# The shared expert's down product inside the last steps of a mixture-of-experts loop

## What was changed

The four down products go to one bank, 6, one in each of the steps 4 to 7 of the last group of sixteen items, behind the other work of the step; each from the second on first waits for the addition of the tile before. VectorE's four additions stand at the end of its steps 5 to 8 of that group. Behind the items TensorE's two waits for items and its four products go, and it waits for the four additions instead.

```diff
+            def ending(q):
+                return isinstance(q, int) and q == E // GROUP - 1
...
-            SH_BANK = (2, 3, 4, 5)
+            SH_BANK, SH_STEP = 6, 4
...
                     def add_shared(t):
                         vec.wait_ge(sh_out, t + 1)
-                        nc.vector.scalar_tensor_tensor(out=xt[:, t], in0=bank[:, SH_BANK[t]], scalar=sgate[:, t:t + 1],
+                        nc.vector.scalar_tensor_tensor(out=xt[:, t], in0=bank[:, SH_BANK], scalar=sgate[:, t:t + 1],
                                                        in1=xt[:, t], op0=ALU.mult, op1=ALU.add).then_inc(sh_added, 1)
...
                         if first(q) and 4 <= m < 4 + TOP + 2:
                             weight_part(m - 4)
+                        if ending(q) and SH_STEP < m <= SH_STEP + NT:
+                            add_shared(m - SH_STEP - 1)
 
                     groups(vec, step)
                     vec.wait_ge(w_step, WEIGHTS)
-                    for t in range(NT):
-                        add_shared(t)
...
                     def shared_down(t):
                         pe.wait_ge(sh_hid, 1)
-                        nc.tensor.matmul(bank[:, SH_BANK[t]], shid[:, t * P:(t + 1) * P], down_w(wsh_sb),
+                        at_least(pe, sh_added, t)
+                        nc.tensor.matmul(bank[:, SH_BANK], shid[:, t * P:(t + 1) * P], down_w(wsh_sb),
                                          start=True, stop=True).then_inc(sh_out, 1)
...
                         if exists(q, m + 5):
                             index_item(q, m + 5)
+                        if ending(q) and SH_STEP <= m < SH_STEP + NT:
+                            shared_down(m - SH_STEP)
 
                     groups(pe, step)
-                    pe.wait_ge(hid_ready, 3 * PIPED)
-                    shared_down(0)
-                    shared_down(1)
-                    pe.wait_ge(eo_ready, PIPED)
-                    shared_down(2)
-                    shared_down(3)
+                    pe.wait_ge(sh_added, NT)
                     pe.wait_ge(sT_ready, PIPED)
```

## The program it belongs to

```python
shared = jnp.dot(silu(jnp.dot(h, shared_gate_w.T)) * jnp.dot(h, shared_up_w.T), shared_down_w.T)
shared = sigmoid(jnp.dot(h, shared_expert_gate_w.T)) * shared
...
def body(acc, xs):
    wgu, wd, w_e = xs
    g, u = jnp.split(jnp.dot(h, wgu.T), 2, axis=-1)
    eo = jnp.dot(silu(g) * u, wd.T)
    return (acc + eo * w_e[:, None], None)
expert_out, _ = lax.scan(body, jnp.zeros_like(h), (gate_up_proj, down_proj, comb.T))
return (expert_out + shared).reshape(b, s, h_dim)
```

## Where the time went without the edit

| | before |
|---|---|
| time, median of 3 runs | 401.09 us (399.31 to 404.9) |
| profiled execution, its time | 402.13 us |
| profiled execution, span | 400.4 us |
| granted TensorE clock, mean share | 0.986 |
| TensorE (PE) busy | 358.9 us, 90% |
| VectorE (DVE) busy | 221.2 us, 55% |
| ScalarE (ACT) busy | 182.9 us, 46% |
| GpSimd (POOL) busy | 173.3 us, 43% |

### One profiled run, no edit

One profiled execution on the slowest core, in us unless ns is written; L12 is line 12 of the kernel. 1 busy time (PEld: TensorE's weight loads), 2 busy tenths in 40 slices (PEclk: granted clock), 3 DMA queues, 4 the chain that ended last, 5 costly groups with the idle time before them and its releaser, 6 DMA issues.

```text
span 400.4 us, 9273 instructions
## 1 busy us (share of the span) xinstructions
PE 358.9 (90%) x2995; PEld 275.5 (69%) x2996; DVE 221.2 (55%) x598; ACT 182.9 (46%) x364; POOL 173.3 (43%) x191
## 2 busy tenths in 40 slices
PE   2369686989998998999899999999999999999966
PEld 2266363334547565799789989898999899999522
DVE  3602232201568466669877656655666666664575
ACT  9304045111434417366455655555555566667200
POOL 0767750040000001467656665666566556665300
PEclk9969999999999999999999999999999999999999
DMA  6888656259970940289999999999989862226896
GB/s 232 277 305 242 192 173 203 92 173 416 419 240 3 387 165 28 67 270 316 323 323 335 328 329 311 320 307 323 302 305 320 292 240 82 79 71 194 284 399 225
DMA packets 34990, 99.02 MB, mean 247 GB/s; under 512 B 9449, under 2 KB 9577, under 8 KB 34810
## 3 DMA queue, kind: packets, MB, share of 16 engines
q1 hardware_dynamic: 21978, 77.47, 56.0%
q0 software_dynamic: 12960, 20.89, 15.8%
HBM read 97.61 MB, written 17.01 MB: 286 GB/s over the span
## 4 chain that ended last, share of the span: by engine, by line
PE 24%; DMA 16%; issue 10%; POOL 7%; DVE 3%; ACT 1%; POOLq 1%; DVEq 0%; ACTq 0%
PE bank L1176 14%; DMA gathered<-tokens,idx 10%; POOL rows L1145 4%; PE bank L1183 4%; DMA rows<-eo,idx 4%; POOL gathered L1140 3%; PE bank L1155 3%; DMA places<-rows 2%; PE bank L1129 1%; PE bank L1561 1%; PE bank L1532 1%; DVE idx L1136 0%; DVE hid L1443 0%; ACT sil L1512 0%; DVE dn_lo L1453 0%
## 5 line engine op out<-in xcount | busy, mean ns | idle before, releaser
L1176 PE MATMUL bank<-slotT,places 128*128 128x112 f32 x1008 | 127.2, 279 | 0.4
L1140 POOL DMA_INDIRECT gathered<-tokens,idx x65 | 65.3, 1004 | 130.2 <-DVE idx L1136 103.5
L1176 PEld LDWEIGHTS bank<-slotT,places 128*128 128x128 f32 x1008 | 117.5, 192 | 1.3 <-issue 0.2
L1145 POOL DMA_INDIRECT rows<-eo,idx x65 | 67.9, 1045 | 27.0 <-issue 20.5
L1443 DVE TENSOR_TENSOR hid<-sil,bank 128x112 f32<-128x112 f32 x65 | 17.6, 271 | 66.2 <-ACT sil L1512 66.0
L1517 ACT ACTIVATE eo<-bank 112x512 f32<-112x512 f32 x65 | 38.8, 597 | 26.9 <-PE bank L1183 26.9
L1512 ACT ACTIVATE sil<-bank 128x112 f32<-128x112 f32 x65 | 17.1, 264 | 59.3 <-PE bank L1176 59.3
L1453 DVE TENSOR_TENSOR dn_lo<-places,dn_hi 128x512 fp32r<-128x512 f32 x63 | 43.3, 688 | 0.0
L1155 PEld LDWEIGHTS bank<-ident,gathered 112*128 112x128 f32 x260 | 29.5, 140 | 16.3 <-DMA gathered<-tokens,idx 7.9
L1118 DVE TENSOR_TENSOR pick<-slot,posp 128x448 bf16<-128x448 bf16 x64 | 39.2, 614 | 0.9 <-DVE over_slot L1373 0.9
L1507 ACT ACTIVATE dn_hi<-places 128x512 fp32r<-128x512 f32 x63 | 39.6, 629 | 0.0
(11 more groups left out here) (217 smaller groups left out, 473.4 us busy)
## 6 DMA issues: line engine op xcount, KB each, us to landing
places<-in_w_expert SPq DMA_DIRECT2D x63, 768.0 KB, 7.6
places<-rows SPq DMA_DIRECT2D x7, 1024.0 KB, 9.4
cbuf<-in_ctx_both SPq DMA_DIRECT2D x16, 256.0 KB, 4.2
places<-in_ctx_both SPq DMA_DIRECT2D x16, 256.0 KB
places<-in_w_qkv SPq DMA_DIRECT2D x1, 2048.0 KB, 8.4
last<-in_w_expert SPq DMA_DIRECT2D x2, 768.0 KB, 12.7
gathered<-tokens,idx POOLq DMA_INDIRECT x65, 6.2
rows<-eo,idx POOLq DMA_INDIRECT x65, 6.8
```

Source lines behind the costliest of these rows:

```text
L1140: return nc.gpsimd.indirect_dma_start(gathered[0:slots, b], None, tokens, bass.IndirectOffsetOnAxis(ap=idx[0:slots, u, 0:1], axis=0), boun ...
L1145: return nc.gpsimd.indirect_dma_start(rows, bass.IndirectOffsetOnAxis(ap=idx[0:slots, u, 1:2], axis=0), eo[0:slots, b], None, bounds_check ...
L1176: ins = nc.tensor.matmul(bank[:, 2 + b, half * SL:(half + 1) * SL], gate_w(w, half, k), slotT[:, b, k], start=(k == 0), stop=(k == KD - 1))
```

## On the chip

Change in run time: +3.0%.

| | before | after |
|---|---|---|
| time, median of 4 runs | 400.31 us (399.31 to 404.9) | 412.64 us (410.87 to 414.19) |
| ratio to before | | 1.0297, 95% interval 1.0257 to 1.0338 |
| profiled execution, span | 400.4 us | 411.5 us |
| granted TensorE clock, mean share | 0.986 | 0.983 |
| TensorE (PE) busy | 358.9 us | 363.3 us |

A forecast was written before the change was run, and what follows sets the result against it. TensorE, without a gap, was taken to bound the last sixteen items, and the last scatter and rank load the end. Products 3.6 plus waits 6.5 gave 10.1 us; 401.1 + 10.1 = 411.2 us, 8 times in 10 between 406.8 and 413.5.

The forecast's parts named there:

- Taking the shared work out of the tail: Behind the items: removing four products (3.59 us) and four additions (3.26 us) beside the scatter should give about nothing.
- The products in the items: Within the last sixteen items: four shared products on TensorE, 0.90 us each, add 3.6 us and move the whole tail.
- The additions fitted into VectorE's waiting: Within the items: each addition, 0.82 us, fits into VectorE's wait of 1.02 us for each item.
- The wait for the addition: Within the items: the single bank makes TensorE idle 2.16 us in each of three steps, 6.5 us in all.
- Nothing behind the items wins it back: Behind the items: stores and rank loads follow the items, so nothing there can recover the added time.
- The strongest way that was named to a faster time: Tail work holds back the sums, products fit without a wait, 3.3 us of additions go: 397.8 us; no separate chance.
- The middle case: Within the items: the products are paid and the wait is hidden, giving 404.7 us; no separate chance.

## Review

### Why the prediction was right, and the term it left out

The main cause of the slowdown is that TensorE waits for VectorE within the items. The shared products share one bank, so each waits for the addition of the tile before, and that addition stands at the end of VectorE's work of the same step. In the trace after, TensorE idles 2.00, 2.00 and 2.01 us, each time until an addition ends, in steps of the kernel in which it had no gap before (busy for 12.50 of 12.50 us). With that wait alone added to the kernel before, by a dummy addition, and every product left behind the items, the kernel took 411.86 us against 401.5; with the whole change it took 412.64 against 400.31. With the whole change and each addition one step earlier, so that no wait is left, it took 404.21. The near agreement of 411.86 and 412.64 is partly chance: in the traces of the steps concerned, the wait alone cost 4.9 us in gaps and 3.5 at a lower clock, the whole change 6.4 in gaps, 1.6 at a lower clock and 3.4 in products.

- **Taking the shared work out of the tail gives nothing.** That was predicted, and so it was. With the shared products and additions left out altogether the kernel took 403.28 us beside 401.5, ratio 1.0036 (0.9999 to 1.0074). The load of the last rank was still the last transfer that the end waited for, and VectorE's wait for such loads grew from 4.4 to 11.1 us.
- **The products in the items cost their own length.** Predicted were 3.6 us for the four. With the wait taken away by adding each tile one step earlier, the steps in question took 3.41 us more than before in the trace, about 0.85 for each product, and the kernel took 404.21 us, ratio 1.0051 (1.0013 to 1.0088), which is 2.0 us more (0.5 to 3.5). The additions fitted into VectorE's waiting, as predicted: it still waited 1.21 us for the next item.
- **The wait for the addition.** Predicted were three gaps of 2.16 us, 6.5 in all. The first step with a gap grew by 2.99 us; less a product of 0.85 that is 2.14, and three times that is 6.4.
- **The clock was not in the sum.** The prediction came to 10.1 us, with nothing for a lower clock, and the measured difference is 11.9 (0.0297 x 400.3). In the trace after, the granted clock was 0.50 in the 2.0 us right behind the second gap and had a mean of 0.69 in the 2.3 us after that. The two steps that this touched grew by 3.92 and 3.70 us and not by 2.99, so it cost 0.93 + 0.71 = 1.64 us.
- **Nothing behind the items wins it back.** That was predicted too: from step 9 of the last group, the first one without shared work, to the end it is 49.7 us after and 49.5 before.

By the traces the stretch from step 4 to step 9 of the last group grew by 11.46 us: 3.4 for the products, 6.4 for the gaps, 1.6 for the clock. The predicted 411.2 us was 1.4 below the measured 412.64. Taken as differences, 10.1 against 11.9, the miss is 1.8, as the prediction started from 401.1 us and the kernel before has 400.31 here; the missing term is about that size, in the one execution that was traced.

The strongest way that was named to a faster time, that the shared work in the tail holds back the sums, is what the kernel without that work refutes. The middle case, products paid and the wait hidden, named 404.7 us. The kernel with the additions one step earlier is this case, and took 404.21. That this is so near is in part luck: the difference named was 3.6 us, and it was 3.41 in the trace of the steps but 2.0 (0.5 to 3.5) in the time.

### What to carry to other kernels

When work of two engines shares one buffer in a software pipeline, ask in which step, and where in that step, the engine that frees the buffer gets to it: here one step's difference in the place of the additions is worth about 8 us (27.09 against 19.04 in the traces of the steps concerned, 412.64 against 404.21 in the medians). Moving work off a tail pays only if the chain that ends last runs through it; here work that stood beside the last scatter, ahead of a 10 us load, was free there, and its products cost their full length, 3.41 us in the trace, on the engine that bounds the loop.

### What the runs showed of the hardware

The granted clock fell to half, from the level of 2.4 GHz to that of 1.2, behind some gaps of 1.5 to 2 us between bursts of TensorE work, and not behind others. In these steps of the changed kernel, with three gaps of 2.0 us, it was 1.00 up to the second gap, 0.50 from 349.9 to 351.9 us, and 1.00 again from 354.2; behind the third it did not fall. With the wait alone, in gaps of 1.91, 1.51 and 1.51 us, it was lower behind the first and the second (means of 0.73, 0.57 and 0.68), and 1.00 behind the third. With no gap ahead of the products it was 1.00 in every stretch of those steps. So a wait on a busy TensorE can cost more than its length: 1.6 us on top of 6.4 in the changed kernel, and 3.5 on top of 4.9 with the wait alone. That the gaps, and not the products, bring the fall is shown by these two other kernels, one with the wait and no product there, one with the products and no wait; why it comes behind one gap and not behind another is open.

The Trainium skill, page "TensorE: Matmul & The Clock Gate", section "Part 1: The HAM clock gate", says that "the default state is throttled, and activity releases the throttle". The trace agrees with the release: the clock went from 0.50 back to 1.00 while TensorE worked without a gap, from 349.9 to 354.2 us.
